# Zeros in the weights of the rows beside, a shared row in late strips, and other front and tail chains

### Which function is being tuned?

```python
# x: (32, 64, 128, 128) f32; G = 32 groups of 2 channels
x = x + conv3x3(sign(gn(x)), sign(weight))                 # layer 0, 64 -> 64 channels
# layer 1
h = einsum('oc,bchw->bohw', w_in, gn(x))                    # 64 -> 256 channels
h = irfft2(rfft2(h in 8x8 patches) * fft_params)            # per channel
h = depthwise_conv3x3(h, w_dw)                              # zero padding of one pixel
x1, x2 = split(h, 2, axis=1)
x = x + einsum('oc,bchw->bohw', w_out, gelu(x1) * x2)       # 128 -> 64 channels
```

### Which lines change?

Four parts.

1. Convolution: the three pairs of depth 64 become pairs of depth 128, with zeros in the half of the weights that isn't wanted. The weights grow from 576 to 768 columns; their signs are made by two VectorE operations at the start instead of one on ScalarE.
2. Front: the signs of strip 0 are an activation of their own; strips 14 and 15 are convolved one after the other instead of together; four of the statistics' slots move by 4 strips.
3. Late strips (42 to 59): TensorE leaves row 7 out of its second column, VectorE does it with three taps of one row, and the order of its taps changes.
4. Tail (strips 60 and 61): one B tap moves from VectorE to ScalarE, and GpSimd adds it.

```diff
-SLOTS_STATS = {..., 5: (27,), 9: (28,), 13: (29,), 17: (30,), 21: (31,)}
+SLOTS_STATS = {..., 5: (27,), 13: (28,), 17: (29,), 21: (30,), 25: (31,)}
+LATE_ROW = 7
-ORDER = "BBBBABBBA"
+LATE_ORDER = "BBBaBaBaBABA"
 SHARED_ORDER = "BBBBaBaBaBAA"
-def shared(n):
-    return fourth_copy(n) and n < SHARED_STRIPS
+def middle_row(n):
+    return PS if not fourth_copy(n) else SHARED_ROW if n < SHARED_STRIPS else LATE_ROW
 def vector_ops(n):
...
-    rows = {"A": (0, PS), "B": (0, PS), "a": (SHARED_ROW, PS - SHARED_ROW)}
-    order = SHARED_ORDER if shared(n) else ORDER
+    rows = {"A": (0, PS), "B": (0, PS), "a": (middle_row(n), PS - middle_row(n))}
+    order = SHARED_ORDER if n < SHARED_STRIPS else LATE_ORDER
...
-TAIL_ORDER = "0000000" "11111212122" "L2L2R2LRLRLRLLRRR"
+TAIL_ORDER = "000000" "1111212122" "L2L2R2LRLRLRLLRRR"
+def multiplied_twice(n):
+    return n in (TAIL, TAIL + 1)
+def closing_tap(n):
+    return ADDED_TAP - 2 if multiplied_twice(n) else ADDED_TAP - 1
...
             def join(n):
                 pool.wait_ge(tapped, taps_done(n, 1))
                 pool.wait_ge(product_done, n + 1)
-                nc.gpsimd.tensor_tensor(second[:, :, :], product[:, :, :], second[:, :, :], ALU.add).then_inc(joined, 1)
+                nc.gpsimd.tensor_tensor(second[:, :, :], product[:, :, :], second[:, :, :],
+                                        ALU.add).then_inc(joined_once if multiplied_twice(n) else joined, 1)
+                if multiplied_twice(n):
+                    pool.wait_ge(joined_once, n - TAIL + 1)
+                    pool.wait_ge(tail_product_done, n - TAIL + 1)
+                    nc.gpsimd.tensor_tensor(second[:, :, :], tail_product, second[:, :, :], ALU.add).then_inc(joined, 1)
...
+            def first_sign():
+                act.wait_ge(centred, 1)
+                nc.scalar.activation(signs[:, 1:1 + PAIRS, 1:W + 1], strip_x(0),
+                                     ACT.Sign, bias=neg_mean[:, 0:1]).then_inc(first_signed, 1)
...
+            def multiply_again(n):
+                act.wait_ge(joined, n)
+                nc.scalar.activation(tail_product, window(n, 1, ADDED_TAP - 1, 0, PS), ACT.Copy,
+                                     scale=w_dw_sb[:, 1, ADDED_TAP - 1:ADDED_TAP]).then_inc(tail_product_done, 1)
...
             mean_part(0)
-            act.wait_ge(conv_weights, 16)
-            nc.scalar.activation(w_conv[:, :], w0_sb, ACT.Sign).then_inc(conv_signs, 1)
             act.wait_ge(pool_cleared, 7)
-            sign_part(0)
+            first_sign()
+            sign_part(0, 1)
...
             def conv_beside(bank, m):
                 row = 1 + PAIRS * place(m)[1]
                 for dx in range(3):
-                    of = w_conv[:, 384 + C * dx:384 + C * dx + C]
-                    nc.tensor.matmul(bank[64:128], of[0:64], signs[0:64, row + 1:row + 1 + PAIRS, dx:dx + W],
+                    of = [w_conv[:, 384 + 128 * dx + C * p:384 + 128 * dx + C * p + C] for p in range(2)]
+                    nc.tensor.matmul(bank[64:128], of[0], signs[:, row + 1:row + 1 + PAIRS, dx:dx + W],
                                      start=False, stop=(dx == 2))
-                    last = nc.tensor.matmul(bank[0:64], of[64:128], signs[64:128, row - 1:row - 1 + PAIRS, dx:dx + W],
+                    last = nc.tensor.matmul(bank[0:64], of[1], signs[:, row - 1:row - 1 + PAIRS, dx:dx + W],
                                             start=False, stop=(dx == 2))
...
-                    there = SHARED_ROW - 4 if dx and q and shared(n) else 4
+                    there = middle_row(n) - 4 if dx == 1 and q and n < TAIL else 4
...
-                first_two(m)
+                if m < STRIPS - 2:
+                    first_two(m)
+                else:
+                    first_conv(m)
+                    first_conv(m + 1)
...
+            dve.wait_ge(conv_weights, 16)
+            nc.vector.tensor_scalar(out=negative, in0=w0_sb, scalar1=0.0, scalar2=None, op0=ALU.is_lt).then_inc(negative_done, 1)
+            dve.wait_ge(negative_done, 1)
+            nc.vector.scalar_tensor_tensor(out=w_conv[:, :], in0=w0_sb, scalar=0.0, in1=negative,
+                                           op0=ALU.is_gt, op1=ALU.subtract).then_inc(conv_signs, 1)
             first_add(0)
```

More of the change, by code:

```diff
@@ L26 @@
 BANK = 512
+CONV_COLUMNS = 3 * (2 * C + 2 * C)
 GROUPS = N // 2
@@ L43 @@
 EARLY_STATS = (X_RING + 2, X_RING + 10)
-SLOTS_STATS = {0: (19, 20, 21), 1: (22, 23), 2: (24, 25), 3: (26,), 5: (27,), 9: (28,), 13: (29,), 17: (30,), 21: (31,)}
+SLOTS_STATS = {0: (19, 20, 21), 1: (22, 23), 2: (24, 25), 3: (26,), 5: (27,), 13: (28,), 17: (29,), 21: (30,), 25: (31,)}
 FIRST_SIGNS = (SIGN_LEAD + 1) // 2
@@ L205, in preact_layers @@
         w_out_sb = sb("w_out_sb", [128, C])
-        w_conv = sb("w_conv", [128, TAPS * C], BF16)
+        w_conv = sb("w_conv", [128, CONV_COLUMNS], BF16)
         moments = sb("moments", [128, STRIPS, 6])
@@ L221, in preact_layers @@
         start_room = filtered[:, :, :, :].rearrange("p a b c -> p (a b c)")
-        w0_sb = start_room[:, 0:TAPS * C]
+        w0_sb = start_room[:, 0:CONV_COLUMNS]
         fft_sb = start_room[0:5 * PS, 1024:1024 + 2 * HID]
         pick_sb = start_room[0:5 * PS, 2048:2048 + 128]
+        negative = gate[:, 0:w0_sb.shape[1]]
         zero_rows = turned[:, :, :].rearrange("p t f -> p (t f)").bitcast(BF16)[:, 0:BANK]
@@ L258, in preact_layers @@
         last_second = copied_h[:, 1].rearrange("p a b -> p (a b)").rearrange("p (y x) -> p y x", x=W)
+        tail_product = stat_x[:, 0]
         last_gate = filtered[:, 2].rearrange("p a b -> p (a b)")
@@ L288, in preact_layers @@
         signed = sem("signed")
+        first_signed = sem("first_signed")
+        negative_done = sem("negative_done")
         rstd_done = sem("rstd_done")
@@ L314, in preact_layers @@
         joined = sem("joined")
+        joined_once = sem("joined_once")
+        tail_product_done = sem("tail_product_done")
         gated = sem("gated")
@@ L594, in variance_part, with sign_part @@
                 nc.scalar.copy(variance, side[:, 0:1]).then_inc(side_free, 1)
-            def sign_part(g):
+            def sign_part(g, skipped=0):
                 b, k = divmod(g, STRIPS // 2)
@@ L607, in sign_part @@
                         act.wait_ge(conv_full, m - FIRST_CONVS + 1)
-                nc.scalar.activation(signs[:, 1 + PS * k:1 + PS * k + PS, 1:W + 1], group_x(g),
+                done = PAIRS * skipped
+                nc.scalar.activation(signs[:, 1 + PS * k + done:1 + PS * k + PS, 1:W + 1], group_x(g)[:, done:, :],
                                      ACT.Sign, bias=neg_mean[:, 0:1]).then_inc(signed, 1)
+            def first_sign():
+                act.wait_ge(centred, 1)
+                nc.scalar.activation(signs[:, 1:1 + PAIRS, 1:W + 1], strip_x(0),
+                                     ACT.Sign, bias=neg_mean[:, 0:1]).then_inc(first_signed, 1)
             def keep_conv(m):
@@ L789, in _ @@
             seed(TAIL + 1)
+            multiply_again(TAIL)
             keep_pixels(LAST - 1, 1, 0)
@@ L799, in _ @@
             pad_bottom(LAST)
+            multiply_again(TAIL + 1)
             keep_projection(TAIL)
@@ L838, in conv_pairs @@
                 _, s = place(m)
-                if m < FIRST_CONVS + 2:
+                if m == 0:
+                    pe.wait_ge(first_signed, 1)
+                elif m < FIRST_CONVS + 2:
                     pe.wait_ge(signed, min(m // 2 + 1 + m % 2, STRIPS // 2 * (m // STRIPS + 1)))
@@ L1126, in add_taps @@
                             dve.wait_ge(side_full, USES[n + 3, "P"])
-                    if c and tap == ADDED_TAP - 1 and n == LAST:
+                    if c and tap == closing_tap(n) and n == LAST:
                         dve.wait_ge(framed, 2 * LAST)
                         goes = last_second[:, row:row + rows, :]
-                    elif c and tap == ADDED_TAP - 1:
+                    elif c and tap == closing_tap(n):
                         if real(n - 1):
@@ L1251 @@
     pair = np.stack([np.stack([by_tap[1], by_tap[0]], 2), np.stack([by_tap[2], by_tap[1]], 2)], 0)
-    beside = np.stack([by_tap[2], by_tap[0]], 0)
+    zero = np.zeros_like(by_tap[0])
+    beside = np.stack([np.stack([by_tap[2], zero], 2), np.stack([zero, by_tap[0]], 2)], 0)
     w0 = np.concatenate([pair.transpose(0, 2, 1, 3, 4).reshape(2 * C, 6 * C),
-                         beside.transpose(0, 2, 1, 3).reshape(2 * C, 3 * C)], 1)
+                         beside.transpose(0, 2, 1, 3, 4).reshape(2 * C, 6 * C)], 1)
     taps = a["L1_conv_w_dw"].reshape(2 * HID, 3, 3)[:HID].reshape(4, QUAD, 3, 3)
```

### What does the profiler show before the change?

How to read it: one execution, slowest core, us unless ns; L and a number is a source line. 1 busy time by engine, 2 the same in 40 slices (tenths; PEclk the granted TensorE clock), 3 DMA queues, 4 the chain that set the end, 5 groups by cost and what they waited for, 6 DMA issues and landing times.

```text
span 900.9 us, 18702 instructions; the slowest of 8 cores (896.9 to 900.9 us)
## 1 busy us (share of the span) xinstructions
PE 862.1 (96%) x6831; PEld 521.4 (58%) x6831; DVE 819.3 (91%) x812; ACT 695.6 (77%) x1027; POOL 720.2 (80%) x376
## 2 busy tenths in 40 slices
PE   0989999999999999999999999999999999999996
PEld 0347666565566566666656665665566666666641
DVE  0565999999999999999999999999999999989998
ACT  4777887887878887887878788777787787777762
POOL 0001699988989999899999999999898988888875
PEclk9999999999999999999999999999999999999998
DMA  9999889899899989988998998888788888888865
GB/s 189 218 213 198 204 179 209 202 209 219 192 213 208 215 196 210 217 195 198 202 214 198 206 210 198 202 182 200 164 199 194 196 202 198 204 197 202 185 154 118
DMA packets 134494, 178.13 MB, mean 198 GB/s; under 512 B 19508, under 2 KB 102020, under 8 KB 134404
## 3 DMA queue, kind: packets, MB, share of 16 engines
q1 hardware_dynamic: 134116, 176.81, 88.6%
q10 hardware_dynamic: 288, 0.13, 0.1%
HBM read 25.96 MB, written 16.78 MB: 47 GB/s over the span
## 4 chain that ended last, share of the span: by engine, by line
PE 74%; SPq 12%; DVE 7%; DMA 4%; issue 2%; ACT 1%; ACTq 0%; DVEq 0%
PE sums L926 20%; PE fresh L911 15%; PE mixed_h L888 13%; PE mixed_h L911 8%; PE side L958 5%; PE side L870 5%; SPq L383 5%; SPq L416 4%; DVE sums L1134 3%; PE fresh L852 3%; DMA band<-plane 3%; PE side L864 2%; PE fresh L844 2%; DVE mixed_h L1134 2%; SPq L388 1%
## 5 line engine op out<-in xcount | busy, mean ns | idle before, releaser
L1134 DVE SCALAR_TENSOR_TENSOR sums<-plane,w_dw_sb,sums 128x1024 f32<-128x1024 f32 (+1 forms) x558 | 593.5, 1103 | 9.9 <-ACT sums L675 2.1
L494 POOL TENSOR_TENSOR filtered<-copied_h,gains 128x1024 f32<-128x1024 f32 x121 | 284.3, 2371 | 32.0 <-ACT copied_h L637 28.7
L926 PE MATMUL sums<-band,diagonals 128*32 128x512 f32 (+2 forms) x2064 | 217.2, 560 | 5.4 <-DMA band<-plane 5.2
L911 PE MATMUL fresh<-sq,filtered 128*128 128x128 f32 x1216 | 174.2, 287 | 0.0
L911 PEld LDWEIGHTS fresh<-sq,filtered 128*128 128x128 f32 x1216 | 147.3, 191 | 45.1 <-issue 43.8
L637 ACT COPY copied_h<-mixed_h 128x1024 f32<-128x1024 f32 x121 | 121.4, 1003 | 51.2 <-PE mixed_h L888 51.1
L510 POOL TENSOR_TENSOR gate<-second,gate 128x1024 f32<-128x1024 f32 x63 | 149.2, 2368 | 8.6
L501 POOL TENSOR_TENSOR second<-product,second 128x1024 f32<-128x1024 f32 x63 | 150.1, 2383 | 3.7 <-DVE second L1134 3.7
L888 PE MATMUL mixed_h<-w_in_sb,spectra 64*128 64x256 f32 x1024 | 145.2, 402 | 0.9 <-DVE filtered L1107 0.9
L888 PEld LDWEIGHTS mixed_h<-w_in_sb,spectra 64*128 64x128 f32 x1024 | 88.3, 186 | 86.8 <-issue 79.1
L926 PEld LDWEIGHTS sums<-band,diagonals 128*32 128x32 f32 (+1 forms) x2064 | 61.6, 109 | 130.6 <-issue 126.1
(11 more groups left out here) (105 smaller groups left out, 877.6 us busy)
## 6 DMA issues: line engine op xcount, KB each, us to landing
band<-plane SPq DMA_DIRECT2D x756, 130.0 KB, 3.0
band<-plane SPq DMA_DIRECT2D x240, 129.8 KB, 2.8
X<-in_x SPq DMA_DIRECT2D x64, 256.0 KB, 6.1
result<-X SPq DMA_DIRECT2D x56, 256.0 KB, 3.9
stat_x<-in_x SPq DMA_DIRECT2D x16, 256.0 KB, 6.2
band<-in_x SPq DMA_DIRECT2D x16, 256.0 KB, 7.0
result<-X SPq DMA_DIRECT2D x14, 128.0 KB, 2.5
X<-plane SPq DMA_DIRECT2D x12, 130.0 KB, 2.4
```

The source lines that it names most:

```text
L494: nc.gpsimd.tensor_tensor(filtered[:, u % UNITS, :, :], copied_h[:, u % 2, :, :], gains[:, :].unsqueeze(1).broadcast_to([128, 4, 2 * HID]) ...
L911: last = nc.tensor.matmul(bank[:, r, :], filtered[:, u % UNITS, 2 * (r % 2) + r // 2, HID * c:HID * c + HID], to_pixels, start=True, stop= ...
L926: last = nc.tensor.matmul(rows[QUAD * g:QUAD * g + QUAD, 0:there], diagonals[0:deep, 4 * dx + g, :], copies[0:deep, g, 4 * q:4 * q + there ...
L1134: nc.vector.scalar_tensor_tensor(out=goes, in0=window(n, c, tap, row, rows), scalar=w_dw_sb[:, c, tap:tap + 1], in1=there, op0=ALU.mult, o ...
```

### How fast was the old version?

| what | value |
|---|---|
| the profiled execution: its own time, its span | 902.72 us, 900.9 us |
| busy share of the span: TensorE, VectorE, ScalarE, GpSimd | 96%, 91%, 77%, 80% |
| chain that ended last: TensorE, sync queue, VectorE | 74%, 12%, 7% |
| 300 to 320 us (strips with a convolution): TensorE, VectorE, ScalarE, GpSimd busy | 20.00, 19.75, 15.12, 18.79 us |
| 700 to 720 us (late strips): the same | 20.00, 19.15, 14.91, 18.53 us |
| start of L926 to start of L926 in the chain, early (312.05, 325.05) | 13.00 us |
| VectorE's idle time before its gate tap, late strip at 708.56 us, until TensorE's L958 | 0.53 us |
| front: last x load seen by ScalarE, then the second mean on TensorE (L822) | 47.77 us, 48.97 us |
| front: first sign starts (L608), first convolution starts (L844) | 26.54 us, 27.82 us |
| tail, GpSimd's last product (L554) starts, lasts | 893.06 us, 1.26 us |
| granted TensorE clock, means of the cores | 0.995 to 0.999 |

### Did it help?

Run time went up by 0.75%.

The changed kernel takes 908.76 us (median of 6 runs, 908.28 to 910.26) against 902.64 us (median of 6, 901.53 to 904.65) before: ratio 1.0075, 95% interval 1.0062 to 1.0088. It is slower by 6.1 us where 893.5 us was forecast. The granted TensorE clock is nearly the same (0.993 to 0.998 over the cores, 0.995 to 0.999 before), which can't account for 6 us.

A forecast was written before the change was run, and what follows sets the result against it. TensorE was taken to set the pace in nearly every strip, VectorE close behind and binding late strips after the change; 7.1 + 1.2 + 0.6 + 0.4 = 9.3 us gained, giving 893.5 us, range 888.5 to 900.5.

The forecast's parts named there:

- four terms: Whole kernel: gains of 7.1 us in convolution strips, 1.2 us in late strips, 0.6 us front, 0.4 us tail.
- The step that failed: Late strips: VectorE binds at about 11.95 us instead of 12.01 us a strip, 0.07 x 18 = 1.2 us gained.
- the terms that it names: Late strips, VectorE: three one-row taps added at about 0.26 us each, three waits of 0.12 us spared, seed adds 0.2 us.
- The convolution strips: 42 strips: zeros keep 128 rows, saving most of 0.23 us; 0.17 us x 42 = 7.1 us, capped by VectorE.
- The strongest rival: Convolution pairs: two 128-row matmuls into different columns may not overlap, 0.4 us more a strip, near 920 us; slower overall 0.09.
- Front and tail: Front: splitting strips 14 and 15 gives about 0.6 us; tail: VectorE loses two operations, GpSimd gains two, 0.4 us.

### Why was the prediction wrong?

Forecast: 893.5 us, a gain of 9.3 us, from four terms. Measured: 908.76 us against 902.64 us, a loss of 6.1 us (ratio 1.0075, 1.0062 to 1.0088).

**The main cause.** VectorE's B taps complete, strip by strip, a sum that ScalarE seeds; its A taps complete a sum that TensorE begins, and the last of them is called the gate tap. In the late strips (42 to 59) the new order of VectorE's taps makes a ring of waits bind that lasts 12.71 us, where TensorE's work had set 12.01 us: +10.9 us from strip 41 to strip 59. Between VectorE's first tap that needs TensorE's sums and its last B tap there are now 5.55 us of its operations, where there were 3.83 us. So the last B tap ends 1.05 us after TensorE's projection (707.88 against 706.83 us), where it had ended 0.41 us ahead of it (708.03 against 708.44 us). ScalarE waits for it in order to seed the next sum, and the copy of the projection stands behind the seed in ScalarE's fixed order, though its data is ready 2 us sooner; the side bank stays full, TensorE idles 0.70 us before its transposes and taps, and VectorE idles 0.68 us before its first one-row tap, which delays the last B tap again. With only those two ScalarE operations swapped in the late strips, and no work taken from any engine, a late strip takes 11.93 us and the kernel 897.74 us: 11.0 us less. With the taps of late strips in the order of the early ones it takes 12.03 us a strip and 899.4 us, with the late strips as they were 12.01 us a strip and 900.07 us.

**The step that failed.** The prediction took the late strips to be bound by VectorE's own work, at 11.95 us, and counted 1.2 us won. It priced the seed that stands between the last B tap and the next strip's first at 0.2 us, and VectorE's next B tap does start 1.35 us after the gate tap instead of 1.20. It gave as the reason that the last B tap now stands one operation before the next strip's first, but it stood there before as well (last B tap at 706.75 us, gate tap at 708.56, next B tap at 709.76); what had hidden the seed was VectorE's idle time of 0.53 us ahead of the gate tap. What the prediction left out, and so put at nothing, is what else stands behind the seed in ScalarE's queue: the projection's copy, TensorE's transposes and its taps. It asked what the late tap does to the operation that waits for it by name, and not to those that merely come after it in order. VectorE's own work was forecast closely: without the ring binding, the strip takes 11.93 us. Part of that is luck, as the terms that it names, counted from the strip before, give 12.01 - 0.53 + 0.78 - 0.36 + 0.2 = 12.10 us.

**The convolution strips: right way, too large.** Forecast 7.1 us (0.17 us in 42 strips); the zeros alone measured 4.0 us (902.65 to 898.7 us), with 0.11 us in a strip. Two things were mis-sized. The forecast took all 0.23 us beyond six passes as the price of going from 128 rows to 64 and back. But the changed kernel has a like price between the 128x128 array and two tiles of 128x64. In the front, where both kinds alternate, its timeline reads

```profile
30.51 1.48 PE L884 MATMUL sums<-signs,w_conv 128*128 128x512 bf16 x6
31.92 0.40 PE L893 MATMUL sums<-signs,w_conv 128*64 128x512 bf16 x1
...
32.16 0.38 PE L893 MATMUL sums<-signs,w_conv 128*64 128x512 bf16 x1
...
33.03 0.38 PE L893 MATMUL sums<-signs,w_conv 128*64 128x512 bf16 x1
33.34 0.82 PE L884 MATMUL sums<-signs,w_conv 128*128 128x512 bf16 x3
```

that is 1.41 us there and 1.42 us back for six passes each way. Before the change it was the same: from 32.44 us (64x64 pairs) to 33.85 us (128x128) to 35.27 us (pairs again), 1.41 and 1.42 us. Inside a group the pairs start 0.218 us apart (32.16 to 33.03 us for four), so a step costs about 0.1 us beyond six passes, or 0.13 to 0.14 us beyond the forecast's 6 x 0.213 us. The Trainium skill says in "TensorEngine Tiling (Array Packing)", Key Properties, that changing the tiling mode, not only the tile, drains the engine. The trace fits that, for a step in columns as for one in rows. What the zeros save in a strip is the step between the 64x64 pairs and the projection's 128x64 pairs: from the first of the six passes to the end of the projection it is 2.37 instead of 2.52 us, 0.15 us. And of these 0.15 us VectorE, whose own work takes 12.89 us, lets 0.11 us through; its limit was seen, but as 12.84 us (13.00 less 0.16 us of idle time) instead of 12.89 us.

**The strongest rival: not what happened.** The forecast's way to slower was that two matmuls that both stream 128 rows into different columns would not overlap, at +0.4 us in every convolution strip. In the changed kernel the two start together (both at 31.92 us) and the next pair 0.24 us later. The Trainium skill says in "TensorE: Matmul & The Clock Gate", Step-by-step: what each phase is for, that data reaches the array over several separate buses, of which tiling in columns by two takes more than a standard matmul does. What was measured fits that.

**Front and tail.** Forecast 0.6 and 0.4 us. The mean over the eight cores of the first gate tap's start is 97.4 to 97.5 us in the four profiled kernels with the new front, and 98.1 and 98.0 us in the two with the old one: 0.5 to 0.7 us, as forecast. Which part of the new front brings it was not tried. On the slowest core it is 1.1 us, of which 0.75 us stood already when the second mean ran (48.22 instead of 48.97 us). That point differs between executions: with the new front and the early order of taps in late strips it is at 49.07 us. In the tail it is 0.2 us on the slowest core: VectorE's two spared taps are matched by GpSimd's two additions of 2.37 us each, and its last product starts 7.6 us before the end (898.77 of 906.4 us) against 7.8 us before the change (893.06 of 900.9 us). In the kernel's time none of it shows. With zeros, front and tail changed the kernel took 900.07 us, with the zeros alone 898.7 us. Between the first and the last gate tap, where both have the same strips but for the moved statistics, the first took 751.1 us and the second 750.0 us in the mean of the cores, so what the front won was lost again.

**What stays open.** The kernels without the ring came out 1 to 3 us above what stretches of steady strips promise, and the time is that of the slowest core, the one with the longest single strips. Such strips, of over 13.5 us among those of 12.89 or 13.00 us, are not new: the kernel before has them too (14.98 and 14.26 us on its slowest core). Nor do they fall at random. Over all eight cores, in the two kernels with the old slots of the statistics they are the strips behind the gate taps of strips 8 or 12. In the four kernels with these slots moved by 4 they are those behind strips 12 or 16, but for one of 13.94 us and one of 16.0 us. They moved by the same 4 strips as the statistics, which suggests a link that no run tested by itself. Some show waits of TensorE for the copies into `band` (from 100 to 630 us 3.3 us in all before, 3.9 us after, 5.2 us with ScalarE's two operations swapped). Which transfer comes late was not tried.

### What carries over to other kernels?

When an engine's order is changed so that an operation ends later than the work around it, look at its waiter on the other engine and then at everything behind that waiter in the waiter's own queue: an engine that works in a fixed order passes the delay on to data that has nothing to do with it. Look also at how much work has come between an operation that waits for another engine and the one that others wait for, since that is a link of the loop. Sum the links around the loop (tap, seed, copy, transpose, taps, tap) and compare with the busiest engine's work; the larger one is the period. When all engines show idle time and the chain of waits scatters over several of them, look for such a ring. Here it was enough to swap the ready operation ahead of the waiting one (11.0 us).

Filling unused rows with zeros earned here only what it spared in changes between tile shapes (0.15 us a strip, of which 0.11 us came through); count those steps in the order that the engine really runs.

### What did the runs show of the hardware?

- A change from 128x128 to 128x64 tiles costs as much as one to 64x64 tiles: either way 1.41 and 1.42 us for six bf16 passes and one step, where passes alone start 0.218 us apart.
- Two bf16 matmuls of 128 rows and 512 columns into different halves of the array's columns run in the time of one: they start at most 10 ns apart, with 0.22 to 0.24 us from pair to pair.
- From the start of the first one-row tap to that of the last B tap (seven operations: three one-row taps, three B and one A) VectorE takes 5.55 us. With 1.19 us for each full tap where two sums alternate, a one-row tap costs 0.26 us, as was forecast from the two-row ones.
